# Output projection by token tile, with its weights loaded during attention and both layer norms kept on the tile

### Which function is being tuned?

```python
x = L0_attn_x                                    # [4, 2048, 2048] float32
x = x + layernorm(attn(layernorm(x)))            # causal, 16 heads of 128
x = x + layernorm(ffn(layernorm(x)))

# attn: qkv = x @ w_qkv.T + b_qkv; out = softmax(q k.T / sqrt(128) + causal) v
#       return out @ w_out.T + b_out             # w_out [2048, 2048]
# ffn:  gate_w, up_w [8192, 2048] and down_w [2048, 8192] are rebuilt from control points
#       by cubic interpolation; return (silu(x @ gate_w.T) * (x @ up_w.T)) @ down_w.T
# layernorm(x) = (x - mean) / sqrt(var + 1e-5), over the last axis
```

### What does the change do?

The weights of the output projection now have a tile of their own, `wo` of 128 x 32768, and GpSimd's queue loads it in 16 pieces of 128 x 2048 while attention runs. The projection goes by tile of 128 tokens: `attnout` is the stationary operand, the weights stream, and the product comes out with tokens on the partitions, in 6 PSUM buffers of 512 columns. VectorE adds the bias and takes `bn_stats` of each piece, ScalarE applies the first norm, GpSimd adds the residual, VectorE takes `bn_stats` of the sum, ScalarE applies the second norm, TensorE transposes the tile after the next tile's matmuls, and ScalarE stores the features into `xy`, the buffer that held attention's output. `xmid` is still stored to DRAM, for the last residual, but is no longer read for the second norm. The block with the transposes and the block of the second norm are gone.

```diff
...
         bqkv = ctx.enter_context(nc.sbuf_tensor("bqkvsb", [128, 48], F32))
         col = ctx.enter_context(nc.sbuf_tensor("colsb", [128, 16], F32))
         idx = ctx.enter_context(nc.sbuf_tensor("idxsb", [128, 64], mybir.dt.uint32))
+        xy = ctx.enter_context(nc.sbuf_tensor("xysb", [128, 16 * TPC], BF16))
 
         (const_ld,) = sems("const_ld")
         with nc.Block() as blk:
...
                     for i in range(4):
                         y.wait_ge(kv_st[i], 16 * 32)
 
-        attnout = qscope.enter_context(nc.sbuf_tensor("attnout", [128, H * TPC], BF16))
+        attnout = xy
+        wo = qscope.enter_context(nc.sbuf_tensor("wosb", [128, H * D], BF16))
+        (wo_ld,) = sems("wo_ld")
         with contextlib.ExitStack() as cc:
             cmask = cc.enter_context(nc.sbuf_tensor("cmasksb", [128, 16 * 512], BF16))
             kb = [cc.enter_context(nc.sbuf_tensor(f"kb{i}", [128, S], BF16)) for i in range(2)]
...
                             sum_and_av(it, C - 1)
                     broadcast(2 * H - 1)
 
+                @blk.gpsimd
+                def _(g):
+                    for h in range(H):
+                        g.dma_start(out=wo[:, h * D:(h + 1) * D],
+                                    in_=woutT[h * 128:(h + 1) * 128, :]).then_inc(wo_ld, 16)
+
                 @blk.scalar
                 def _(s):
                     def copy_broadcast(it):
...
                     scale_out(2 * H - 1)
 
         with contextlib.ExitStack() as dc:
-            yfeat = dc.enter_context(nc.sbuf_tensor("yfeat", [128, 16 * TPC], BF16))
-            wo = [dc.enter_context(nc.sbuf_tensor(f"wosb{i}", [128, 4096], BF16)) for i in range(2)]
...
+            xt = [dc.enter_context(nc.sbuf_tensor(f"xtD{i}", [128, D], F32)) for i in range(3)]
+            yt = [dc.enter_context(nc.sbuf_tensor(f"ytD{i}", [128, D], F32)) for i in range(2)]
+            xn = [dc.enter_context(nc.sbuf_tensor(f"xnD{i}", [128, D], BF16)) for i in range(2)]
+            st = [dc.enter_context(nc.sbuf_tensor(f"stD{i}", [128, 24], F32)) for i in range(4)]
+            mv = [dc.enter_context(nc.sbuf_tensor(f"mvD{i}", [128, 8], F32)) for i in range(4)]
+            pd = [dc.enter_context(nc.psum_tensor(f"pd{i}", [128, 512], F32)) for i in range(6)]
+            ptr = [dc.enter_context(nc.psum_tensor(f"ptrD{i}", [128, 1024], BF16)) for i in range(2)]
+            dx_ld, dx_st = ring("dx_ld", 3), ring("dx_st", 3)
+            (bo_ld, o_mm, o_ev, stat, dev, norm_a, add_x, norm_b, tr_mm, tr_ev) = sems(
+                "bo_ld", "o_mm", "o_ev", "statD", "devD", "norm_a", "add_x", "norm_b", "tr_mmD", "tr_evD")
+
+            with nc.Block() as blk:
                 @blk.sync
                 def _(y):
                     def load(to):
...
+                        if to >= 3:
+                            y.wait_ge(dx_st[to % 3], 16 * (to // 3))
+                        y.dma_start(out=xt[to % 3][:, :],
                                     in_=x_row[_own_tile(to) * 128:_own_tile(to) * 128 + 128, :]
...
+                                    ).then_inc(dx_ld[to % 3], 16)
+
+                    y.dma_start(out=bout[:, :], in_=bout_d[:, :]).then_inc(bo_ld, 16)
+                    for to in range(3):
+                        load(to)
                     for to in range(8):
...
+                        y.wait_ge(add_x, to + 1)
                         y.dma_start(out=xmid[to * 128:(to + 1) * 128, :],
...
+                                    in_=xt[to % 3][:, :]).then_inc(dx_st[to % 3], 16)
+                        if 1 <= to and to + 2 < 8:
+                            y.wait_ge(norm_b, to)
+                            load(to + 2)
+                    for i in range(3):
+                        y.wait_ge(dx_st[i], 16 * len(range(i, 8, 3)))
 
                 @blk.tensor
                 def _(t):
+                    def transposes(to):
+                        t.wait_ge(norm_b, to + 1)
+                        for hc in range(16):
+                            if hc % 8 == 0 and to >= 1:
+                                t.wait_ge(tr_ev, 2 * (to - 1) + hc // 8 + 1)
+                            mm = t.matmul(ptr[hc // 8][:, (hc % 8) * 128:(hc % 8) * 128 + 128],
+                                          xn[to % 2][:, hc * 128:hc * 128 + 128], ident[:, :],
+                                          is_transpose=True, start=(hc % 8 == 0), stop=(hc % 8 == 7))
+                            if hc % 8 == 7:
+                                mm.then_inc(tr_mm, 1)
+
                     for to in range(8):
...
+                        for j in range(4):
+                            n = 4 * to + j
+                            if n >= 6:
+                                t.wait_ge(o_ev, n - 5)
+                            for h in range(H):
+                                if n == 0 and h == 0:
+                                    t.wait_ge(wo_ld, 16 * H)
+                                mm = t.matmul(pd[n % 6][:, :], xy[:, h * TPC + to * 128:h * TPC + to * 128 + 128],
+                                              wo[:, h * D + j * 512:h * D + j * 512 + 512],
+                                              start=(h == 0), stop=(h == H - 1))
+                            mm.then_inc(o_mm, 1)
+                        if to >= 1:
+                            transposes(to - 1)
+                    transposes(7)
 
                 @blk.vector
                 def _(v):
+                    def mean_and_scale(m, s4, b, k):
+
+                        v.wait_ge(stat, b + 4)
+                        v.bn_aggr(m[:, 0:2], s4[:, :]).then_inc(stat, 1)
+                        v.wait_ge(dev, k)
+                        v.reciprocal(m[:, 3:4], m[:, 2:3]).then_inc(stat, 1)
+                        v.wait_ge(stat, b + 6)
+                        v.tensor_scalar(m[:, 4:5], m[:, 0:1], m[:, 3:4], -1.0, ALU.mult, ALU.mult).then_inc(stat, 1)
+
+                    def first(to, j):
+
+                        n = 4 * to + j
+                        v.wait_ge(o_mm, n + 1)
+                        if to >= 2:
+                            v.wait_ge(add_x, to - 1)
+                        v.tensor_tensor(yt[to % 2][:, j * 512:j * 512 + 512], pd[n % 6][:, :],
+                                        bout[:, j * 512:j * 512 + 512], ALU.add).then_inc(o_ev, 1)
+                        v.wait_ge(o_ev, n + 1)
+                        v.bn_stats(st[to % 2][:, 6 * j:6 * j + 6],
+                                   yt[to % 2][:, j * 512:j * 512 + 512]).then_inc(stat, 1)
+
+                    def second(to, b):
+                        v.wait_ge(add_x, to + 1)
+                        for j in range(4):
+                            v.bn_stats(st[2 + to % 2][:, 6 * j:6 * j + 6],
+                                       xt[to % 3][:, j * 512:j * 512 + 512]).then_inc(stat, 1)
+                        mean_and_scale(mv[2 + to % 2], st[2 + to % 2], b, 2 * to + 2)
+
+                    v.wait_ge(bo_ld, 16)
                     for to in range(8):
...
+                        first(to, 0)
+                        first(to, 1)
+                        if to >= 1:
+                            second(to - 1, 14 * to - 5)
+                        first(to, 2)
+                        first(to, 3)
+                        mean_and_scale(mv[to % 2], st[to % 2], 14 * to, 2 * to + 1)
+                    second(7, 14 * 8 - 7)
 
                 @blk.scalar
                 def _(s):
+                    def store_features(to):
+                        for g in range(2):
+                            s.wait_ge(tr_mm, 2 * to + g + 1)
+                            s.copy(AP(xy, (g * 8) * TPC + to * 128, [[16 * TPC, 128], [TPC, 8], [1, 128]]),
+                                   ptr[g][:, :]).then_inc(tr_ev, 1)
+
+                    def deviation(m, b):
+                        s.wait_ge(stat, b + 5)
+                        s.activation(m[:, 2:3], m[:, 1:2], AF.Sqrt, bias=EPS, scale=1.0).then_inc(dev, 1)
+                        s.wait_ge(stat, b + 7)
+
+                    def second(to, b):
+                        m = mv[2 + to % 2]
+                        deviation(m, b)
+                        if to >= 2:
+                            s.wait_ge(tr_mm, 2 * (to - 1))
+                        s.activation(xn[to % 2][:, :], xt[to % 3][:, :], AF.Identity, bias=m[:, 4:5],
+                                     scale=m[:, 3:4]).then_inc(norm_b, 1)
+
                     for to in range(8):
...
+                        if to >= 1:
+                            second(to - 1, 14 * to - 5)
+                        if to >= 2:
+                            store_features(to - 2)
+                        m = mv[to % 2]
+                        deviation(m, 14 * to)
+                        s.activation(yt[to % 2][:, :], yt[to % 2][:, :], AF.Identity, bias=m[:, 4:5],
+                                     scale=m[:, 3:4]).then_inc(norm_a, 1)
+                    second(7, 14 * 8 - 7)
+                    store_features(6)
```

(50 more changed lines are left out.)

### What does the profiler show before the change?

How to read it: one execution, slowest core, us unless ns; L and a number is a source line. 1 busy time by engine, 2 the same in 40 slices (tenths; PEclk the granted TensorE clock), 3 DMA queues, 4 the chain that set the end, 5 groups by cost and what they waited for, 6 DMA issues and landing times. The chain is left out here.

```text
span 2528.8 us, 25109 instructions; the slowest of 8 cores (2509.9 to 2528.8 us)
## 1 busy us (share of the span) xinstructions
PE 1846.4 (73%) x7680; PEld 701.8 (28%) x7680; DVE 829.3 (33%) x1212; ACT 676.3 (27%) x1156; POOL 301.0 (12%) x305
## 2 busy tenths in 40 slices
PE   2289999999957776777766951366666967899874
PEld 1234444444411111111112420212222322333331
DVE  6712222222223444334341047633332322211205
ACT  3200000000024343333432112233333433444433
POOL 0000000000000000000000000033333442311203
PEclk9999999999967777777777975578888988999997
DMA  4466544454220000000004535433326464323226
GB/s 151 124 70 73 81 78 73 73 86 73 55 76 25 34 17 34 17 34 34 17 17 61 73 111 205 157 109 117 115 99 199 146 189 135 98 79 88 83 96 241
DMA packets 143229, 230.32 MB, mean 91 GB/s; under 512 B 10112, under 2 KB 113152, under 8 KB 135680
## 3 DMA queue, kind: packets, MB, share of 16 engines
q1 hardware_dynamic: 65792, 163.69, 19.6%
q0 software_dynamic: 77312, 65.03, 15.5%
HBM read 211.90 MB, written 50.33 MB: 104 GB/s over the span
## 5 line engine op out<-in xcount | busy, mean ns | idle before, releaser
L408 PE MATMUL pq<-x2T,wq 128*128 128x512 bf16 x2560 | 555.9, 380 | 17.5 <-DMA wq<-wqkvT 17.3
L408 PEld LDWEIGHTS pq<-x2T,wq 128*128 128x128 bf16 x2560 | 250.9, 98 | 322.2 <-issue 22.8
L559 ACT ACTIVATE pT<-psc 128x512 bf16<-128x512 f32 x384 | 229.2, 598 | 318.4 <-PE psc L532 318.3
L532 PE MATMUL psc<-qall,kb 128*128 128x512 bf16 x384 | 174.3, 470 | 71.3 <-DVE attnout L568 51.8
L426 DVE TENSOR_SCALAR kst<-pq,bqkvsb 128x512 bf16<-128x512 f32 x128 | 96.1, 751 | 346.0 <-PE pq L408 346.0
L585 DVE TENSOR_TENSOR pT<-pT,cmasksb 128x512 bf16<-128x512 bf16 x256 | 108.8, 425 | 290.6 <-ACT pT L559 290.3
L1072 PE MATMUL py<-dzs,dcoef 128*128 128x512 bf16 x704 | 185.6, 386 | 1.2 <-DVE xyE L1136 1.2
L499 PE MATMUL pav<-pT,vT 128*128 128x512 bf16 x384 | 169.6, 442 | 0.0
L497 PE MATMUL prow<-pT,onessb 128*1 128x512 bf16 x384 | 164.4, 428 | 5.4 <-DVE pT L585 1.8
L559 ACT ACT_TABLE_LOAD x1 | 1.3, 1283 | 601.5 <-PE psc L532 601.5
L793 POOL DMA_INDIRECT act_d<-gact,idxsb x128 | 124.5, 972 | 252.4 <-DVE gact L923 234.8
(11 more groups left out here) (89 smaller groups left out, 1746.0 us busy)
## 6 DMA issues: line engine op xcount, KB each, us to landing
wq<-wqkvT POOLq DMA_DIRECT2D x24, 1024.0 KB, 13.7
gb<-g_basis SPq DMA_DIRECT2D x26, 640.0 KB, 4.5
xt<-x_row SPq DMA_DIRECT2D x16, 1024.0 KB, 5.0
kvbuf<-kst SPq DMA_DIRECT2D x128, 128.0 KB, 2.2
db<-d_basis SPq DMA_DIRECT2D x32, 480.0 KB, 3.5
gtap<-g_tap SPq DMA_DIRECT2D x13, 640.0 KB, 5.2
kb<-kvbuf SPq DMA_DIRECT2D x16, 512.0 KB, 3.7
vb<-kvbuf SPq DMA_DIRECT2D x16, 512.0 KB, 4.7
```

Source lines behind the costliest of these rows:

```text
L408: mm = t.matmul(pq[tix][:, :], wq[w % 2][:, hc * 256 + (oc % 2) * 128:hc * 256 + (oc % 2) * 128 + 128], x2T[:, hc * S + tg * 512:hc * S + ...
L532: t.matmul(psc[c % 4][:, :], kb[h % 2][:, c * 128:c * 128 + 128], q_all[:, h * TPC + ts * 512:h * TPC + ts * 512 + 512], start=True, stop= ...
L559: s.activation(pT[ts][:, c * 512:c * 512 + 512], psc[c % 4][:, :], AF.Exp, bias=0.0, scale=SCALE).then_inc(p_exp, 1)
```

### What were the times without the change?

| what | value |
|---|---|
| time, median of 3 runs | 2531.4 us (2529.95 to 2532.47) |
| the profiled execution: own time, span of its slowest core | 2530.37 us, 2528.8 us |
| spans of all cores | 2509.9 to 2528.8 us |
| granted TensorE clock, by core | 0.858 to 0.863 of full speed |
| busy: TensorE matmul, VectorE, ScalarE, GpSimd | 1846.4, 829.3, 676.3, 301.0 us |
| weight slice for the qkv projection, 1024 KB, issue to landing (median) | 13.7 us |
| keys of one head, 512 KB, issue to landing (median, max around the start of attention) | 3.7 us, 12.5 us |

### What was predicted before the run?

The stage between attention and feed-forward was taken to lie wholly on the path, its new tile period set by matmuls, transposes and TensorE's waits on norms. 2531 - 133 + 6 is 2404; predicted 2407 us, 2390 to 2428 us in 8 of 10.

### What happened to the run time?

New time over old: 0.9589, so faster.

| what | before | after |
|---|---|---|
| time, 4 executions each | median 2531.93 us (2529.95 to 2542.65) | 2428.84, 2430.9, 2470.14 and 2555.7 us |
| span of the slowest core in the profiled execution | 2528.8 us | 2427.0 us |
| ratio, with its 95% interval | | 0.9589 [0.9543, 0.9635] |

In two of the four executions of the kernel after (2470.14 and 2555.7 us) one die ran at a lower granted clock; the ratio leaves them out. 0.9589 of 2531.4 us is 2427 us: about 104 us less, 20 us above the forecast number and 1 us inside the upper bound of the range, 2428 us. The two times that the ratio uses lie 1 and 3 us above that bound.

What follows compares the result with a forecast made beforehand.

Steps and rivals of the forecast that it cites:

- 133 us less for the stage between attention and the feed-forward part: Between attention and feed-forward: the stage takes about 150 us where 283 us stood, 133 us less.
- 3 us on top of that sum: Whole kernel: the terms sum to 2404 us, the predicted time is 2407 us.
- That all 283 us between attention and the feed-forward part lie on the path: From attention's last matmul to the last feature copy: three stages without overlap, 283 us, all on the path.
- That the wait for the first weights goes: Ahead of the output projection: the change removes the 19.3 us wait for weights.
- The period of a tile: Projection with both norms: 15 us of TensorE work plus 1 to 2 us waiting in most tiles, 16 us.
- the chain of one tile: Both norms of a token tile, from its last matmul to its transposes: about 17 us, beside one tile's matmuls.
- the part behind the last matmul: End of the stage: the last tile's chain, transposes and copies take 20 us.
- the add on GpSimd: Residual add in a tile's norm chain: 2048/1280 x 2.88 = 4.6 us.
- That pauses in each tile may cost clock: TensorE during the projection: small clock losses from pauses in each tile could add some 5 to 20 us.
- The weights beside the first heads: Start of attention: loading 16.8 MB of float32 weights delays attention's first loads by some 6 us.
- The forecast's case for a slower kernel: Low clock doubles projection matmul time (+109 us), weights slow attention by 25 us: 2540 us; slower given 1%.
- a slow add on GpSimd: Residual add in the norm chain: if slower, it lengthens every tile's period by up to half its excess.

### Why was the forecast nearly right in its sum, and where it was off?

The forecast was 2407 us, with a range of 2390 to 2428 us: 133 us less for the stage between attention and the feed-forward part, 6 us more for loading the weights beside attention, and 3 us on top of that sum, for which it named no term. Measured were 2427 us.

The main cause of the gain is that both layer norms of a token tile now run beside the next tile's matmuls. Before, the output projection took 115 us and then the norms 148 us, with TensorE all but idle; now the projection and the norms together take 154.5 us instead of 263.9 us, 109 us less, of a span that shrank by 102 us in all; another 17 us came from the wait for the first weights, and 28 us were lost ahead of attention. With the same instructions but without the overlap they took 267.6 us, and the whole kernel 2555 us, against 2429 us. So the gain is the overlap; cheaper norm instructions and the sums that are no longer read back from DRAM explain some 12 us of it, by an estimate that takes 16 us of lower clock out of the 267.6.

**That all 283 us between attention and the feed-forward part lie on the path: right.** Shortening this stretch by 126.8 us shortened the kernel by as much, less what came back at the start of attention.

**That the wait for the first weights goes: right.** It fell from 19.3 to 2.0 us. It goes only because of the early load. By token tile the projection needs all weights for its first tile, and with the load moved behind attention it waited 56.1 us.

**The period of a tile, forecast at 16 us: near, measured 17.0 us.** The forecast put the chain of one tile, from its last matmul through both norms to its transposes, at about 17 us, built from durations of other lines. On the last tile it took 16.0 us, and the part behind the last matmul, forecast at 20 us, took 20.3 us. The durations held: the add on GpSimd, estimated at 4.6 us from a 128 x 1280 product, took 4.51 us. "GPSIMD Engine Reference" of the Trainium skill, in 3.1 Elementwise, gives 4497 ns for such an add of 2048 float32 elements; the trace agrees with its 4510 ns. What the sum left out was an order: ScalarE copied the features of two tiles back behind the second norm, and the transposes waited for the PSUM it freed, in every tile 1.04 us longer than for the norm and 0.31 us more between their two halves. With the copies ahead of the norm the period was 15.75 us, and the whole stretch from attention to the feed-forward part 149.9 us, where 150 us had been forecast and 157.1 us measured. This step was 7 us off.

**That pauses in each tile may cost clock: right to keep small.** With pauses of some 2 us per tile the granted clock stayed 1.00. After one pause of 3.3 us a tile's matmuls took 15.7 us instead of 14.0, and without the overlap, with 16 us of idle time in every tile, they took 15.9 us in each. The forecast had allowed 5 to 20 us more for such losses, and those in the projection were the 1.7 us of that one tile.

**The weights beside the first heads, forecast to delay attention by some 6 us: this is the term that failed; it was 28 us.** It was a guess without a row behind it. (The forecast's case for a slower kernel named 25 us for it, but only together with a low clock through the whole projection, which did not come.) The loads ahead of attention, 4.19 MB of mask, keys and values, took 14.6 us of the 16 DMA engines' time with the weights beside them, and 13.4 us alone (60.9% of 22 us). The weights, 16.8 MB read as float32 and cast on the way, took 48.7 us of it (69.5% of 70 us), and they are issued in the same microseconds. TensorE waited 46.9 us for the first values instead of 18.9 us. With the weights held back until the first half of head 0 was done, the wait was 17.7 us and the kernel took 2404.44 us in the profiled execution, 2408.8 us in the median of four. With half of the weights held back the delay hardly fell; it follows the engine time of the weights up to a cap. In the 40 us from 700 us on, the first loads had 27.7% of the engines and the weights 75.5%, in the profile's rough shares:

```profile
q0 software_dynamic: 1386, 5.09, 75.5%
q1 hardware_dynamic: 1959, 3.23, 27.7%
```

Both queues are served side by side, so the first loads end either when their 14.6 us have been served at about 0.3 of the engines, or soon after the weights run out, whichever comes first. The first end can be checked against the landings: 14.6 / 0.277 is 52.7 us, as an estimate, and the last of these loads landed 52.4 us after the first was issued. TensorE waits for the first head's values, which landed some 9 us before that. Runs that issued only some of the 16 weight pieces at the start show both ends. The mean wait of TensorE for the first values, over the eight cores, was:

| pieces issued at the start | mean wait | delay against the kernel before | engine time of the pieces |
|---|---|---|---|
| kernel before | 16.4 us | | |
| none until half of head 0 was done | 15.9 us | -0.5 us | 0 |
| 4 | 28.9 us | 12.5 us | 12.2 us |
| 8 | 41.7 us | 25.3 us | 24.3 us |
| all 16 (kernel after) | 43.3 us | 26.9 us | 48.7 us |

Up to 8 pieces the delay is the engine time of the weights; the other 8 added 1.6 us to it. The rule was formed after the result with 8 and 16 pieces; the one with 4 pieces was forecast by it, and came. "DMA: Bandwidth & Descriptors" of the Trainium skill, in Queues, rings and completion order, says that a DMA engine goes round the queues that have work and switches between packets; this case agrees so far as neither queue waited for the other to end; no run shows single switches, and the packets served in the 40 us above, 1386 and 1959, are not one to one.

The sum then stands: 2531 - 127 + 28 - 3 = 2429 us. The last 3 us lie in the feed-forward part, whose code is unchanged; they are less than its difference between the cores of one execution, and no run was made for them.

**That the range held is in part luck.** Its upper part stood for clock losses and a slow add on GpSimd. The losses in the projection were about 2 us and the add took what was forecast; the room was filled by the weights' term, 22 us too small, and by the 6 us that the stage gained less than forecast.

### What carries over to other kernels?

When a bulk load is moved beside another stage, look first at what that stage itself loads at its start, and count the engine time of both from the share of the 16 DMA engines: here the delay was the bulk's engine time, up to a cap of some 27 us. One wait that holds the bulk load back until the first loads have landed left attention as long as before (632.9 us) and ended it 28.7 us earlier; by the times the kernel gained some 21 us (median 2408.8 us against 2428.84 and 2430.9 us). And where a tile's chain is longer than its matmuls, write down each engine's program order beside the chain: two copies of 1.9 us in all, placed behind the norm that everything waits for instead of ahead of it, lengthened every tile by 1.25 us.

### What did the runs show that was not expected?

- The casting loads on GpSimd's queue took more engine time than the bytes they write suggest: 8.39 MB written (16.8 MB read) took 48.7 us of all 16 engines, 5.8 us per MB written or 2.9 us per MB read, while the plain loads of mask, keys and values beside them took 14.6 us for 4.19 MB, 3.5 us per MB.
- Halving the bulk load that ran beside the first loads took only 1.6 us from TensorE's mean wait, and cutting it to a quarter took away 14.4 us.
- Pauses of about 2 us in every 17 us left TensorE's granted clock at 1.00; one pause of 3.3 us was followed by 10 us at a mean of 0.83.
